# Window attention in steps of 16 images: q copied ahead of the exponential, values spread in another place, x turned and normalised for a whole step in two banks, scores in one bank

### What is the reference?

```python
def _gn(v, G=32, eps=1e-5):          # group norm, two channels to a group
    g = v.reshape(B_, H_, W_, G, C_ // G)
    m = jnp.mean(g, axis=(1, 2, 4), keepdims=True)
    s = jnp.var(g, axis=(1, 2, 4), keepdims=True)
    return ((g - m) / jnp.sqrt(s + eps)).reshape(v.shape)

WS, STRIDE, GRID, HEADS, HEAD_DIM = 3, 2, 4, 4, 16
qkv = jnp.einsum('bhwc,oc->bhwo', _gn(x), w_qkv)
q, k, v = ...                        # 16 overlapping windows of 3 x 3 pixels, 4 heads
attn = jnp.einsum('bhwid,bhwjd->bhwij', q, k) * HEAD_DIM ** (-0.5) + bias
attn = jax.nn.softmax(attn, axis=-1)
out = jnp.einsum('bhwij,bhwjd->bhwid', attn, v)
canvas = ...                         # window outputs added back at their pixels
h1 = jnp.einsum('bhwc,oc->bhwo', canvas, w1) + b1
h1 = gelu(layernorm(h1) * ln_g + ln_b)          # exact gelu, 32 channels
return x + jnp.einsum('bhwc,oc->bhwo', h1, w2) + b2
```

### Which lines change?

x of all 16 images of a step is turned into two banks at once (the second was a bank of the scores), and its statistics, averaging matmul, variance and inverse root are made once for eight columns instead of twice for four. Scores of both halves share one bank. On ScalarE the exponential of the first half comes after the q copy and a copy of turned weights. On VectorE both normalisations stand after the second half's shift, the value spreading of the two halves stands behind the statistics and at the end of the pass. GpSimd's inverse root of the hidden layer stands ahead of its first weighing, and its b2 addition no longer waits for the second scores. SyncE loads the residual first and x last of three DMA groups. Cut of semaphore lists, which go from two of a kind to one, the diff is:

```diff
-        XT, QK, VY, SC, TB, OB, HB = 0, BANK, 2 * BANK, (3 * BANK, 4 * BANK), 5 * BANK, 6 * BANK, 7 * BANK
-        GN_AT, VAR_AT = XT + HCOLS, HB + HCOLS
+        XT, QK, VY, SC, TB, OB, HB = (0, 3 * BANK), BANK, 2 * BANK, 4 * BANK, 5 * BANK, 6 * BANK, 7 * BANK
+        GN_AT, VAR_AT = XT[1] + HCOLS, HB + HCOLS
 
...
             def iteration(i, par):
                 if runs(i, par, LAG_SCORE):
                     get_v(i, par)
+                if runs(i, par, LAG_HID):
+                    load_res(i, par, LAG_HID)
+                if runs(i, par, LAG_PROJ):
+                    put_v(i, par, 0)
                 if runs(i, par, -1):
                     load_x(i, par, -1)
-                if runs(i, par, LAG_PROJ):
-                    put_v(i, par, 0)
-                if runs(i, par, LAG_HID):
-                    load_res(i, par, LAG_HID)
...
-            def group_rstd(i, par, j):
-                pool.wait_ge(gn_var_ready[j], steps(i, par, 0))
-                at = slice(4 * j, 4 * j + 4)
-                nc.gpsimd.tensor_tensor(gn_rstd[:, at], gn_var[:, at], minus_half[:, 0:4],
-                                        ALU.pow).then_inc(gn_rstd_ready[j], 1)
+            def group_rstd(i, par):
+                pool.wait_ge(gn_var_ready, steps(i, par, 0))
+                nc.gpsimd.tensor_tensor(gn_rstd[:, :], gn_var[:, :], minus_half[:, 0:8], ALU.pow).then_inc(gn_rstd_ready, 1)
 
...
-                if runs(i, par, LAG_SCORE):
-                    pool.wait_ge(scored[1], steps(i, par, LAG_SCORE))
...
             def iteration(i, par):
                 if runs(i, par, 0):
-                    group_rstd(i, par, 0)
+                    group_rstd(i, par)
+                if runs(i, par, LAG_HID):
+                    pixel_rstd(i, par)
                 if runs(i, par, LAG_SCORE):
                     weigh(i, par, 0)
                 if runs(i, par, LAG_HID):
-                    pixel_rstd(i, par)
-                if runs(i, par, LAG_HID):
                     add_b2(i, par)
-                if runs(i, par, 0):
-                    group_rstd(i, par, 1)
                 if runs(i, par, LAG_SCORE):
                     weigh(i, par, 1)
 
...
-                if runs(i, par, LAG_SCORE):
-                    exponential(i, par, 0)
                 if runs(i, par, LAG_AV):
                     copy_av(i, par, LAG_AV, 0)
                 if runs(i, par, LAG_PROJ):
                     copy_q(i, par, 0)
                 if runs(i, par, LAG_AV):
                     copy_w(i, par, 1)
+                if runs(i, par, LAG_SCORE):
+                    exponential(i, par, 0)
                 if runs(i, par, LAG_PROJ):
                     copy_k(i, par, 0)
                 if runs(i, par, LAG_AV):
...
-            def group_stats(i, par, j):
-                dve.wait_ge(x_turned[j], steps(i, par, 0))
-                for k in range(PAIRS):
-                    ins = nc.vector.bn_stats(gn_st[:, (4 * j + k) * 6:(4 * j + k + 1) * 6],
-                                             ps[:, XT + k * PX:XT + (k + 1) * PX])
-                ins.then_inc(gn_stat[j], 1)
-                dve.wait_ge(gn_stat[j], steps(i, par, 0))
+            def group_stats(i, par):
+                dve.wait_ge(x_turned, steps(i, par, 0))
+                for n in range(8):
+                    at = XT[n // PAIRS] + n % PAIRS * PX
+                    ins = nc.vector.bn_stats(gn_st[:, n * 6:(n + 1) * 6], ps[:, at:at + PX])
+                ins.then_inc(gn_stat, 1)
+                dve.wait_ge(gn_stat, steps(i, par, 0))
                 nc.vector.memset(gn_tick[:, :], 0.0)
-                for k in range(PAIRS):
-                    ins = nc.vector.bn_aggr(gn_ag[:, (4 * j + k) * 2:(4 * j + k + 1) * 2],
-                                            gn_st[:, (4 * j + k) * 6:(4 * j + k + 1) * 6])
-                ins.then_inc(gn_agg[j], 1)
-
-            def group_var(i, par, j):
-                at = slice(4 * j, 4 * j + 4)
-                dve.wait_ge(gn_pair[j], steps(i, par, 0))
-                nc.vector.tensor_tensor(gn_dev[:, at], view(gn_ag, 0, P, 8 * j, (2, 4)), ps[:, GN_AT:GN_AT + 4],
-                                        ALU.subtract).then_inc(gn_dev_ready[j], 1)
-                nc.vector.tensor_copy(gn_mean[:, at], ps[:, GN_AT:GN_AT + 4])
-                dve.wait_ge(gn_dev_ready[j], steps(i, par, 0))
-                nc.vector.tensor_tensor(gn_dev[:, at], gn_dev[:, at], gn_dev[:, at], ALU.mult).then_inc(gn_sq_ready[j], 1)
-                dve.wait_ge(gn_sq_ready[j], steps(i, par, 0))
-                nc.vector.scalar_tensor_tensor(gn_var[:, at], ps[:, GN_AT + 4:GN_AT + 8], 1e-5, gn_dev[:, at],
-                                               ALU.add, ALU.add).then_inc(gn_var_ready[j], 1)
+                for n in range(8):
+                    ins = nc.vector.bn_aggr(gn_ag[:, n * 2:(n + 1) * 2], gn_st[:, n * 6:(n + 1) * 6])
+                ins.then_inc(gn_agg, 1)
+
+            def group_var(i, par):
+                dve.wait_ge(gn_pair, steps(i, par, 0))
+                nc.vector.tensor_tensor(gn_dev[:, :], view(gn_ag, 0, P, 0, (2, 8)), ps[:, GN_AT:GN_AT + 8],
+                                        ALU.subtract).then_inc(gn_dev_ready, 1)
+                nc.vector.tensor_copy(gn_mean[:, :], ps[:, GN_AT:GN_AT + 8])
+                dve.wait_ge(gn_dev_ready, steps(i, par, 0))
+                nc.vector.tensor_tensor(gn_dev[:, :], gn_dev[:, :], gn_dev[:, :], ALU.mult).then_inc(gn_sq_ready, 1)
+                dve.wait_ge(gn_sq_ready, steps(i, par, 0))
+                nc.vector.scalar_tensor_tensor(gn_var[:, :], ps[:, GN_AT + 8:GN_AT + 16], 1e-5, gn_dev[:, :],
+                                               ALU.add, ALU.add).then_inc(gn_var_ready, 1)
 
             def normalise(i, par, j):
-                dve.wait_ge(gn_rstd_ready[j], steps(i, par, 0))
+                dve.wait_ge(gn_rstd_ready, steps(i, par, 0))
                 after(dve, k_done[j], steps(i, par, 0, 2))
                 for k in range(PAIRS):
                     n = 4 * j + k
                     ins = nc.vector.tensor_scalar(view(xn[par], 0, P, n * GP, (45, 2), (5, 9), (1, 5)),
-                                                  view(ps, 0, P, XT + k * PX, (4, 2), (9, 9), (1, 5)),
+                                                  view(ps, 0, P, XT[j] + k * PX, (4, 2), (9, 9), (1, 5)),
                                                   gn_mean[:, n:n + 1], gn_rstd[:, n:n + 1], ALU.subtract, ALU.mult)
                 ins.then_inc(x_normed[j], 1)
 
             def shift(i, par, j):
                 windows = ((UNIT, 32), (2, 2), (5, 3), (1, 3))
                 dve.wait_ge(scored[j], steps(i, par, LAG_SCORE))
-                nc.vector.tensor_reduce(view(top[j], 0, P, 0, (2, 32), (1, 2)), view(ps, 0, P, SC[j], *windows), AX.XY,
+                nc.vector.tensor_reduce(view(top[j], 0, P, 0, (2, 32), (1, 2)), view(ps, 0, P, SC, *windows), AX.XY,
                                         ALU.max).then_inc(maxed[j], 1)
                 dve.wait_ge(maxed[j], steps(i, par, LAG_SCORE))
                 after(dve, weighted[j], steps(i, par, LAG_SCORE, 1))
                 for w in range(2):
                     ins = nc.vector.tensor_tensor(view(prob[j], 0, P, w * NT, (18, 32), (3, 3), (1, 3)),
-                                                  view(ps, 0, P, SC[j] + 2 * w, (UNIT, 32), (5, 3), (1, 3)),
+                                                  view(ps, 0, P, SC + 2 * w, (UNIT, 32), (5, 3), (1, 3)),
                                                   view(top[j], 0, P, w, (2, 32), (0, 3), (0, 3)), ALU.subtract)
                 ins.then_inc(shifted[j], 1)
 
...
             def iteration(i, par):
-                if runs(i, par, LAG_AV):
-                    widen_v(i, par, LAG_AV, 1)
                 if runs(i, par, LAG_SCORE):
                     shift(i, par, 0)
                 if runs(i, par, 0):
-                    group_stats(i, par, 0)
-                    group_var(i, par, 0)
-                if runs(i, par, LAG_SCORE):
-                    invert(i, par, 0)
+                    group_stats(i, par)
+                if runs(i, par, LAG_AV):
+                    widen_v(i, par, LAG_AV, 1)
                 if runs(i, par, 0):
-                    normalise(i, par, 0)
+                    group_var(i, par)
                 if runs(i, par, LAG_OUT):
                     add_y(i, par, 0)
                 if runs(i, par, LAG_HID):
                     pixel_var(i, par)
                 if runs(i, par, LAG_SCORE):
+                    invert(i, par, 0)
                     shift(i, par, 1)
                 if runs(i, par, 0):
-                    group_stats(i, par, 1)
+                    normalise(i, par, 0)
+                    normalise(i, par, 1)
+                if runs(i, par, LAG_SCORE):
+                    invert(i, par, 1)
+                if runs(i, par, LAG_OUT):
+                    add_y(i, par, 1)
+                if runs(i, par, LAG_HID):
```

(61 more changed lines are left out.)

### Where does the old version spend its time?

One profiled execution on the slowest core, in us unless ns is written; L12 is line 12 of the kernel. 1 busy time (PEld: TensorE's weight loads), 2 busy tenths in 40 slices (PEclk: granted clock), 3 DMA queues, 4 the chain that ended last, 5 costly groups with the idle time before them and its releaser, 6 DMA issues.

```text
span 10395.9 us, 476982 instructions
## 1 busy us (share of the span) xinstructions
PE 9644.4 (93%) x186368; PEld 7742.2 (74%) x186368; DVE 8578.1 (83%) x28705; ACT 7590.2 (73%) x14330; POOL 4840.3 (47%) x4115
## 2 busy tenths in 40 slices
PE   8999999999999999999999999999999999999998
PEld 6777777777777777777777777777777777777776
DVE  7888888888888888888888888888888888888887
ACT  6777777777777777777777777777777777777776
POOL 4444444444444444444444444444444444444444
PEclk9999999999999999999999999999999999999999
DMA  5666666666666666666666666666666666666666
GB/s 143 169 169 169 169 169 170 168 166 169 169 169 168 170 169 168 168 169 170 170 170 169 169 170 168 168 169 167 169 169 169 170 168 168 168 169 168 169 168 157
DMA packets 4215498, 1744.98 MB, mean 168 GB/s; under 512 B 3403680, under 2 KB 4149792, under 8 KB 4215456
## 3 DMA queue, kind: packets, MB, share of 16 engines
q1 hardware_dynamic: 3003040, 1442.28, 55.1%
q10 hardware_dynamic: 1212416, 302.12, 13.4%
HBM read 894.12 MB, written 660.60 MB: 150 GB/s over the span
## 4 chain that ended last, share of the span: by engine, by line
DVE 41%; PE 34%; ACT 12%; issue 12%; DVEq 0%; ACTq 0%; DMA 0%; SPq 0%; POOL 0%; POOLq 0%
DVE vd L593 14%; PE ps L726 8%; PE ps L739 6%; ACT qbd L384 6%; PE ps L686 5%; PE ps L701 5%; PE ps L676 4%; DVE prob L569 4%; DVE xn L556 4%; DVE top L564 4%; ACT L404 3%; DVE total L576 3%; PE ps L714 3%; DVE xres L608 3%; DVE gn_st L529 3%
## 5 line engine op out<-in xcount | busy, mean ns | idle before, releaser
L331 POOL TENSOR_TENSOR gn_rstd<-gn_var,minus_half 128x4 f32<-128x4 f32 x1024 | 1034.3, 1010 | 4167.5 <-DVE gn_var L548 4167.5
L726 PEld LDWEIGHTS ps<-turned,vd 128*64 128x64 f32 x65536 | 2080.7, 138 | 596.6 <-ACT turned L410 519.3
L593 DVE TENSOR_SCALAR vd<-vc,cst 128x512 f32<-128x512 f32 x4096 | 2367.7, 638 | 0.1
L726 PE MATMUL ps<-turned,vd 128*64 128x36 f32 x65536 | 2287.9, 227 | 3.7 <-ACT turned L410 3.7
L410 ACT ACTIVATE turned<-ps 64x288 f32<-64x288 f32 x4096 | 1729.5, 422 | 181.8 <-PE ps L714 135.1
L564 DVE TENSOR_REDUCE top<-ps 128x64 f32<-128x576 f32 x1024 | 770.3, 752 | 1154.0 <-PE ps L701 1153.9
L339 POOL TENSOR_TENSOR wgt<-prob,total 128x288 f32<-128x288 f32 x2048 | 1427.6, 719 | 423.9 <-DVE total L579 423.9
L357 POOL TENSOR_TENSOR xres<-xres,b_row 81x1024 f32<-81x1024 f32 x512 | 1208.8, 2361 | 817.6 <-DMA xres<-in_x 817.6
L686 PE MATMUL ps<-wv_s,xn 128*90 128x128 f32 x8192 | 1097.5, 277 | 221.7 <-DVE xres L608 221.4
L714 PE MATMUL ps<-cst,wgt 128*128 128x128 f32 x8192 | 1299.2, 280 | 0.0
L393 ACT ACTIVATE vnat<-ps 90x512 f32<-90x512 f32 x1024 | 606.8, 593 | 930.6 <-PE ps L686 915.9
(11 more groups left out here) (68 smaller groups left out, 14211.5 us busy)
## 6 DMA issues: line engine op xcount, KB each, us to landing
o_scr<-att ACTq DMA_DIRECT2D x2048, 144.0 KB, 3.7
canvas<-o_scr SPq DMA_DIRECT2D x512, 576.0 KB, 5.7
vc<-v_scr SPq DMA_DIRECT2D x4096, 60.0 KB, 2.2
v_scr<-vnat SPq DMA_DIRECT2D x1024, 180.0 KB, 3.4
kmask<-knat SPq DMA_DIRECT2D x4096, 45.0 KB, 4.3
xin<-in_x SPq DMA_DIRECT2D x512, 320.0 KB, 3.3
xres<-in_x SPq DMA_DIRECT2D x512, 320.0 KB
out_y<-xres SPq DMA_DIRECT2D x512, 320.0 KB, 3.1
```

The source lines that it names most:

```text
L593: ins = nc.vector.tensor_scalar(view(vd[j], 0, P, h * HD, (8 * C, 4), (C, 8), (1, HD)), view(vc[q], 0, P, j * 8 * HD, (IMGS * HD, 4), (HD, ...
L726: ins = nc.tensor.matmul(ps[64 * e:64 * e + 64, to:to + 36], vd[r // 2][:, at:at + C], view(turned[r], 0, P, ((k * 4 + a) * 2 + e) * 18, ( ...
```

### How long did it take before?

| | before |
|---|---|
| median of 3 runs | 10392.21 us |
| the profiled execution: its time, span | 10397.7 us, 10395.9 us |
| granted TensorE clock | 0.997 |
| PE busy | 9644.4 us (93%) |
| DVE busy | 8578.1 us (83%) |
| ACT busy | 7590.2 us (73%) |
| POOL busy | 4840.3 us (47%) |
| DMA, mean rate | 168 GB/s |
| kmask<-knat, issue to landing | 4.3 us |
| vc<-v_scr, issue to landing | 2.2 us |

### What was predicted before the run?

PE was taken to set the pace. From 20.07 us a step, 1.48 was subtracted and 0.4 added back, giving 18.99; times 518 steps, about 9,840 us, with a range of 9,620 to 10,160 us.

### Did it help?

The edit saved 8.1% of the run time.

The changed kernel took 9554.03 us (median of 4 runs, 9551.91 to 9555.89), the kernel before, on the same chip, 10395.76 us. The ratio is 0.9191, 95% interval 0.9175 to 0.9206: 8.1% faster, beyond the fast end of the range. A step takes 9550.0 / 518 = 18.44 us instead of 20.07.

The account below looks back on a forecast made before the run.

Parts of the forecast that it names:

- What is to be had: PE's possible gain per step: 0.75 + 0.45 + 0.28 = up to 1.48 us.
- 0.4 us a step: Part of the possible gain expected to be lost again, about 0.4 us a step.
- PE sets the pace: PE is busy 18.6 us of each 20.07 us step; a reorder can win its idle time, some 1.4 us.
- The key projection waits 0.75 us a step for the q copy: On ScalarE the exponential and its table load precede the q copy; putting it behind could win 0.75 us a step.
- The value projection waits 0.45 us a step for the residual addition: On VectorE the first half's addition comes earlier, well ahead of the second value projection: up to 0.45 us a step.
- One averaging matmul less: On PE one of two averaging matmuls goes, worth 0.28 us a step.
- VectorE's wait of 0.68 us a step for the averaging matmul: On VectorE the value spreading would fill this wait of 0.68 us a step.
- the one I named: First half's masked k, copied through SyncE's queue, lands 4.3 us after issue, about when the scores want it.
- The other race: Value spreading at the end of VectorE's step was called the other close race; no separate size given.
- Sharing one score bank: With one score bank the second scores wait only for the first shift, long done.
- Slower, 10,480 us: Late masked k and VectorE's long tail stall PE over 1.5 us a step: about 10,480 us; chance of slower 0.08.
- A fear of a full queue: A shorter step eats SyncE's slack, its 2.05 us a step of waiting for the k copy.

Follow-up runs that it names:

- before, both moves: Kernel before, with ScalarE's first exponential behind the q copy and the first half's value spreading at the end of VectorE's pass: 10193.81 us, ratio 0.9799.
- before, whole order: Kernel before, with the change's order on ScalarE, VectorE and GpSimd, x in one bank, scores in two, SyncE's order as before: 9709.36 us, ratio 0.9325.

### Why the kernel became 8.1% faster, and why the forecast of 9,840 us was too high

**The main cause is shown: PE no longer stands still, because ScalarE, VectorE and GpSimd do in another order what PE waits for.** With that order alone, x still turned and normalised in halves through one bank, the kernel took 9,709 us against 10,408; PE's idle time fell from 751.5 to 65.7 us and its busy time stayed (9,644 and 9,645 us). The two banks and what else the change has take it from there to 9,554 us, 155 us less: PE is busy for 239.7 us less and idle for 78.8 us more. The order of GpSimd was not tried apart from that of the other two.

**The forecast was 286 us too high by two terms of its sum.** What is to be had was put at 1.48 us a step and came to 1.83, and 0.4 us a step was put down as coming back where 0.18 did.

All kernels side by side, in us. Idle is the span less PE's busy time; the five columns behind it are PE's waits in front of the key projection, the value projection, the turning of x, the averaging matmul and the scores. The time is the median of the runs, the other columns are of one profiled execution (10,064 us for the kernel with the exponential back):

| kernel | time | PE busy | idle | k | v | x | avg. | scores |
|---|---|---|---|---|---|---|---|---|
| before | 10,396 | 9644.4 | 751.5 | 406.3 | 221.7 | 97.1 | 3.9 | 3.1 |
| before, exponential late | 10,959 | 9695.7 | 1262.6 | 8.2 | 335.9 | 895.8 | 3.9 | 1.7 |
| before, first spreading last | 10,107 | 9639.3 | 471.8 | 48.2 | 6.0 | 24.2 | 374.0 | 1.8 |
| before, both moves | 10,194 | 9658.1 | 529.4 | 6.5 | 1.9 | 25.5 | 477.3 | 1.6 |
| before, whole order | 9,709 | 9645.2 | 65.7 | 6.7 | 0.0 | 22.6 | 5.5 | 13.2 |
| changed | 9,554 | 9405.5 | 144.5 | 9.6 | 0.0 | 20.6 | 3.6 | 94.3 |
| changed, exponential back | 10,089 | 9621.9 | 440.5 | 398.0 | 0.0 | 20.6 | 2.8 | 1.3 |
| changed, k masked earlier | 9,441 | 9382.7 | 56.4 | 10.5 | 0.0 | 24.1 | 2.7 | 4.3 |

Point by point:

- *PE sets the pace, and a reorder can win its idle time.* Right. In the kernel with the whole order PE idles 65.7 us of 9,711.
- *The key projection waits 0.75 us a step for the q copy, because the exponential with its table load stands ahead of it.* Right as to cause and size: with the exponential put back into the changed kernel, 398.0 us of that wait return. Incomplete as to what the move needs. Alone on the kernel before it cost 5.3%: VectorE then waited 1,492 us for the exponential's result, and behind the sums in its order stood what PE needed next. With the first half's spreading at the end as well, the move still cost 87 us (10,194 against 10,107 us). It pays in the whole order, where the sums stand later too; that the later sums are what it needs is argued from the rows and was not tried by itself. So the terms of the sum were no independent gains, though their total was right for the change as a whole: 396.7 us at the key projection, 221.7 at the value projection and 142.7 of averaging are 761 us, 1.47 us a step.
- *The value projection waits 0.45 us a step for the residual addition.* Right, but I named the wrong half. The prediction spoke of the first half's addition and the second value projection; the wait is of the first value projection of the next pass for the second half's addition, which ends VectorE's late half. In the changed kernel the 0.62 us addition of the second half ends at 5011.80 us and the value projection behind it starts at 5015.08, 3.3 us later. What moved it forward is the spreading that no longer stands in front, four operations of 3.3 us in all where they overlapped GpSimd's b2 addition: with the first half's spreading moved to the end and nothing else, the wait fell from 221.7 to 6.0 us.
- *One averaging matmul less, 0.28 us a step.* Right: 142.7 us less busy time, 0.28 us in each of 512 steps.
- *VectorE's wait of 0.68 us a step for the averaging matmul is filled by the value spreading.* Not so: it still waits 0.76 us a step. No wait of PE came of it.
- *Up to 1.48 us a step is to be had.* Too small, and this is the term that failed first: with nothing given back at all the sum would have been 18.59 us a step, 9,630 us, still 76 us too high. The fall was (10,395.9 - 9,550.0) / 518 = 1.63 us a step, net. I left out the wait in front of the turning of x, of which 76.5 us went (0.15 us a step), and counted the transposes of x as unchanged work: eight in a row are busy for 401.2 us where twice four took 504.1 (0.20 us a step). The wait stood in the kernel before's own rows; what eight transposes in a row take stood in none of them.
- *About 0.4 us a step comes back.* Too large, the other term that failed, and a figure without a working behind it: the only wait of PE that appeared is the one I named, the scores' for the masked k, and it grew from 3.1 to 94.3 us, 0.18 us a step. Its mechanism was right. SyncE reaches the four masking copies late: in the trace below the k copy is done at 5004.61 + 0.47 = 5005.08 us and the first masking copy starts at 5007.38, behind the loads of x and of the canvas. With the loads of x moved behind the masking copies the wait was 4.3 us and the kernel took 9,441 us. The other race, spreading at the end of VectorE's step, cost PE nothing: the attention matmuls that read the spread values waited 2.0 us in the whole run, 1.8 of them for ScalarE. Sharing one score bank cost nothing either, as forecast: the first matmul into it waited 0.0 us.
- *Slower, 10,480 us, if PE stalls by more than 1.5 us a step.* It did not come to that. The sum was not right either: 1.5 us in place of the 0.4 gives 20.09 us a step, 10,407 us, and 10,480 us takes 1.64 us.

Timeline of the changed kernel (start us, duration us, engine, line, operation; SPq is SyncE issuing DMAs):

```profile
5004.61 0.47 ACT L394 ACTIVATE knat<-ps 128x360 f32<-128x360 f32 x1
...
5005.12 0.40 SPq L232 DMA_DIRECT2D xin<-in_x  x1
...
5005.71 0.66 SPq L233 DMA_DIRECT2D xin<-in_x  x1
...
5006.62 0.71 SPq L286 DMA_DIRECT2D canvas<-o_scr  x1
...
5007.38 2.49 SPq L255 DMA_DIRECT2D kmask<-knat  x4
...
5011.18 0.62 DVE L600 TENSOR_TENSOR xres<-ps,xres 81x512 f32<-81x512 f32 x1
...
5013.40 1.14 PE L686 MATMUL ps<-kmask,qbd 128*32 128x60 f32 x64 [0.27 <-DMA kmask<-knat]
...
5015.08 1.05 PE L671 MATMUL ps<-wv_s,xn 128*90 128x128 f32 x8
```

With both terms as measured the sum would have been 20.07 - 1.48 - 0.15 - 0.20 + 0.18 = 18.42 us a step, 9,540 us.

Not every part was tried by itself. The 155 us between the whole order in one bank and the changed kernel hold the merged averaging (348.8 us busy to 149.5), the transposes in a row (513.5 to 401.2) and the wait for k coming back (13.2 to 94.3); they were read from the rows and not taken apart by runs. SyncE's new order was never undone alone, nor were GpSimd's order and the spreading of the second half moved alone.

On reading PE's busy share: in the Trainium skill, Perfetto Trace Analysis, the section Identifying the Most-Contended Engine says that matmul busy time is a poor measure of how near TensorE is to its limit, since pipelined instructions look smaller in the trace. This case agrees that it is a poor measure: the same 4,096 transposes counted 504.1 us in groups of four and 401.2 us in groups of eight, and the whole order in one bank had PE 99% busy and was still 155 us slower than the changed kernel at 98%.

### What carries over to other kernels?

When the bounding engine waits for results of two in-order engines, trace what stands behind the moved operation in the order of the engine that consumes it: the exponential moved alone cured its wait and cost 5.3%, while in the changed kernel, where the consumers stand later, undoing the move cost 535 us, of which 296 us are idle time. Count every row in which the bounding engine idles, the small ones too, and price work that runs in longer uninterrupted groups by its pipelined time. A fear of a full queue should be priced as how late the transfer lands, per step, since here only 0.18 us of the 0.4 came.

### What did the runs show of the hardware?

**The granted clock fell in some steps, about 2 us after the key projection began, and not in others.** In the kernel with the exponential put back PE waited 0.76 us for the q copy, began the key projection at 5004.14 us and was busy from there on; at about 5006.06 us the granted clock fell to 0.50, the 1.2 GHz level, for about 3.2 us. Busy times of that kernel by stretch (stretch, its length, PE, PEld, DVE, ACT, POOL, then the granted clock, the DMA share and GB/s):

```profile
5004.90:5006.06 1.16, 1.16 (x33) 1.05 (x33) 0.44 (x1) 0.47 (x1) 1.16 (x2) 0.92 0.95 215
5006.06:5007.00 0.94, 0.94 (x7) 0.85 (x5) 0.00 (x0) 0.41 (x1) 0.94 (x1) 0.50 0.65 137
5007.00:5009.30 2.30, 2.30 (x67) 1.64 (x65) 0.00 (x0) 0.85 (x2) 2.30 (x4) 0.51 1.25 212
5009.30:5010.00 0.70, 0.70 (x11) 0.70 (x8) 0.60 (x1) 0.00 (x0) 0.70 (x1) 1.00 0.59 86
```

The scores in it took 1.83 us instead of 1.09. Between 5000 and 5400 us this kernel has 21 waits for the q copy and five such stretches, and the mean clock of its whole span was 0.984. The kernel before has the same wait of 0.75 us a step and a mean clock of 0.997: none of its stretches of 2 us between 5000 and 5400 us was slow, and twice between 2000 and 2400 us the clock fell at the same place in the step. In the kernel with the exponential late alone, where that wait is gone, PE idled longest of all, 1262.6 us, at a clock of 0.999. So neither the wait nor the sum of the idle time decides it alone; what does was not settled.

**The same spreading takes 1.66 or 3.3 us.** Four fp32 operations from SBUF to SBUF on VectorE took 1.66 us at 5012.15 us and 3.33 us at 5005.11 us in the kernel before, where GpSimd's b2 addition (2.35 us from 5004.61) ran beside them. Over the whole kernel they took 2367.7 us before, 1700.0 after, and 1665.7 us when nothing but the first half's spreading was moved away from the b2 addition. GpSimd pays in turn: in the changed kernel its weighing took 1.39 us at 5006.48 and 3.02 us at 5011.34, where the spreading (5012.12, 1.67 us) overlaps it. The Trainium skill, GPSIMD Engine Reference, section Specifications, lists GpSimd's SBUF interfaces as shared with VectorE and names contention with some VectorE instructions; that the two slow each other agrees with these rows, and which of the two loses differed between them.
